# Attention jobs of a graph network: key, query and feed-forward products as three fp32r products of high and low parts

## The diff under test

The 128x512 key products (12), the query products but for the first tile of the first block (11), and the feed-forward products but for the last (11) are no longer one plain 32-bit product each. Each becomes three fp32r products, high by high, high by low and low by high part. For this the weights are split once, at the start of the first attention block. The attention result (bank 6), `y_stage` and the queries' tile of `plane_y` are split for each job by a copy on ScalarE and a subtraction on VectorE; the subtraction of the attention result takes the place of the copy to `sum_stage`. The value products stay as they are. The diff:

```diff
--- before.py
+++ after.py
@@ -143,6 +143,10 @@
         probs_all = at("probs", 96, PROBS * HEADS * TW)
         probs = [probs_all[:, s * HEADS * TW:(s + 1) * HEADS * TW] for s in range(PROBS)]
 
+        fixed_hi, fixed_lo = at("fixed_hi", 140, 6 * P, F32R), at("fixed_lo", 143, 6 * P, F32R)
+        att_hi, att_lo = at("att_hi", 128, TW, F32R), at("att_lo", 130, TW, F32R)
+        y_hi, y_lo = at("y_hi", 132, TW, F32R), at("y_lo", 134, TW, F32R)
+
         y_rows = at("y_rows", 0, N)
 
         unit_hi, unit_lo = at("unit_hi", 12, N, F32R), at("unit_lo", 24, N, F32R)
@@ -183,6 +187,8 @@
         side_ready, side_done = sem("side_ready"), sem("side_done")
         relu_kept, k_hi_kept, q_hi_kept = sem("relu_kept"), sem("k_hi_kept"), sem("q_hi_kept")
         y_squared = sem("y_squared")
+        fixed_hi_kept, fixed_lo_kept, att_hi_kept = sem("fixed_hi_kept"), sem("fixed_lo_kept"), sem("att_hi_kept")
+        y_hi_kept, y_lo_kept = sem("y_hi_kept"), sem("y_lo_kept")
 
         y_out, x_again = sem("y_out"), sem("x_again")
         fl_kept, unit_staged, unit_hi_kept = sem("fl_kept"), sem("unit_staged"), sem("unit_hi_kept")
@@ -227,6 +233,17 @@
 
         last_f = job_f(1, TILES - 1) - 1
         last_side = last_f + 3
+
+        KEYS, QUERIES, FEEDS = range(3)
+
+        def fixed(parts, what, b):
+            return parts[:, (LAYERS * what + b) * P:(LAYERS * what + b + 1) * P]
+
+        def y_split(b, t, queries):
+
+            if b == 0:
+                return 2 * t + queries
+            return 2 * TILES + (t + 1 if t else queries)
 
         block = ctx.enter_context(nc.Block())
 
@@ -615,17 +632,46 @@
                         tanh_done, 1)
                     after(g)
 
+            def fixed_hi_of(what, src):
+                copy(fixed_hi[:, LAYERS * what * P:LAYERS * (what + 1) * P], src[:, :]).then_inc(fixed_hi_kept, 1)
+
+            def att_hi_of(b, tau):
+                act.wait_ge(probs_used, PROBS + BLOCKS * (TILES * b + 1) + tau * BLOCKS)
+                copy(att_hi[:, :], bank(6)).then_inc(att_hi_kept, 1)
+
+            def y_hi_of(job):
+                act.wait_ge(side_done, job + 1)
+                copy(y_hi[:, :], y_stage[:, :]).then_inc(y_hi_kept, 1)
+
+            def query_y_hi_of(t, job):
+
+                act.wait_ge(side_done, job)
+                copy(y_hi[:, :], plane_y[:, tile(t)]).then_inc(y_hi_kept, 1)
+
+            act.wait_ge(loaded, 16 * 8)
             for b in range(LAYERS):
                 def first(g):
                     f = last_tile[b]
+                    if b == 0 and g == 3:
+                        fixed_hi_of(KEYS, wk_s)
+                        fixed_hi_of(QUERIES, wq_s)
+                        fixed_hi_of(FEEDS, ffn_s)
+                    if b == 0 and g == 13:
+                        y_hi_of(f + 2)
+                    if b == 1 and g == 3:
+                        att_hi_of(0, TILES - 1)
+                    if b == 1 and g == 9:
+                        y_hi_of(f)
                     if b == 0 and g == 7:
                         last_gate_of(f)
                     if b == 0 and g == 15:
                         k_hi_of(0, TILES - 1, f + 3)
+                        query_y_hi_of(1, f + 3)
                     if b == 1 and g == 7:
                         relu_of(0, TILES - 1, f)
                     if b == 1 and g == 15:
                         k_hi_of(1, TILES - 1, f + 1)
+                        query_y_hi_of(1, f + 1)
                     if g == 19:
                         q_hi_of(q_hi[:, TW:2 * TW], second_q[b], bank(7))
 
@@ -635,10 +681,17 @@
                     f = job_f(b, t - 1)
 
                     def later(g):
+                        if g == 3:
+                            att_hi_of(b, t - 1)
                         if g == 7:
                             relu_of(b, t - 1, f)
+                        if b == 0 and g == 9:
+                            y_hi_of(f)
                         if b == 0 and g == 15:
                             k_hi_of(1, t - 1, f + 1)
+                            query_y_hi_of(0 if isinstance(t, int) else t + 1, f + 1)
+                        if b == 1 and g == 11 and not isinstance(t, int):
+                            query_y_hi_of(t + 1, f + 1)
                         if b == 1 and g == 19:
                             unit_hi_of(t - 1, f + 2)
                         if g == 19 and not isinstance(t, int):
@@ -950,7 +1003,19 @@
                                    start=(g == 0), stop=(g == BLOCKS - 1))
                 mm.then_inc(probs_used, 1)
 
+            def split_job(what, b, hi, lo):
+                w_hi, w_lo = fixed(fixed_hi, what, b), fixed(fixed_lo, what, b)
+                pe.matmul(bank(7), w_hi, hi[:, :], start=True, stop=False)
+                pe.matmul(bank(7), w_hi, lo[:, :], start=False, stop=False)
+                pe.matmul(bank(7), w_lo, hi[:, :], start=False, stop=True).then_inc(side_ready, 1)
+
             def feed(b, tau, job):
+                pe.wait_ge(att_kept, CREDIT + TILES * b + tau + 1)
+                pe.wait_ge(side_done, job)
+                pe.wait_ge(fixed_lo_kept, 3)
+                split_job(FEEDS, b, att_hi, att_lo)
+
+            def last_feed(b, tau, job):
                 pe.wait_ge(att_kept, CREDIT + TILES * b + tau + 1)
                 pe.wait_ge(side_done, job)
                 pe.matmul(bank(7), ffn_s[:, b * P:(b + 1) * P], sum_stage[:, :], start=True, stop=True).then_inc(
@@ -971,9 +1036,11 @@
                 pe.matmul(bank(7), wh_s[:, 2 * P:3 * P], plane_x[:, N - TW:N], start=True, stop=True).then_inc(
                     side_ready, 1)
 
-            def keys(b, job):
+            def keys(b, t, job):
                 pe.wait_ge(side_done, job)
-                pe.matmul(bank(7), wk_s[:, b * P:(b + 1) * P], y_stage[:, :], start=True, stop=True).then_inc(side_ready, 1)
+                pe.wait_ge(fixed_lo_kept, 3)
+                pe.wait_ge(y_lo_kept, y_split(0 if t else b, t, 0) + 1)
+                split_job(KEYS, b, y_hi, y_lo)
 
             def values(b, job):
                 pe.wait_ge(side_done, job)
@@ -984,8 +1051,8 @@
 
             def queries(b, t, job):
                 pe.wait_ge(side_done, job)
-                pe.matmul(bank(7), wq_s[:, b * P:(b + 1) * P], plane_y[:, tile(t)], start=True, stop=True).then_inc(
-                    side_ready, 1)
+                pe.wait_ge(y_lo_kept, (y_split(b, t - 1, 1) if t else y_split(0, TILES - 1, 1)) + 1)
+                split_job(QUERIES, b, y_hi, y_lo)
 
             def y_to_rows(job):
                 pe.wait_ge(side_done, job)
@@ -1038,13 +1105,13 @@
                     if b == 0 and k == 1:
                         last_f1(f + 1)
                     if k == 2:
-                        keys(b, f + (3 if b == 0 else 1))
+                        keys(b, t, f + (3 if b == 0 else 1))
                     if k == 3:
                         values(b, f + (4 if b == 0 else 2))
                 else:
                     f = job_f(b, t - 1)
                     if b == 0 and k == 2:
-                        keys(1, f + 1)
+                        keys(1, t, f + 1)
                     if b == 1 and k == 2:
                         y_to_rows(f + 1)
                     if b == 0 and k == 3:
@@ -1082,7 +1149,7 @@
                     pe.matmul(dst, hi, unit_lo[:, nodes], start=False, stop=False)
                     pe.matmul(dst, lo, unit_hi[:, nodes], start=False, stop=True).then_inc(cos_ready, 1)
 
-            feed(1, TILES - 1, last_f)
+            last_feed(1, TILES - 1, last_f)
 
             pe.wait_ge(tanh_done, SLOTS + LAYERS * TILES * BLOCKS)
             cosines(0, range(2))
@@ -1291,6 +1358,19 @@
                 dve.wait_ge(probs_used, PROBS + BLOCKS * (TILES * b + 1) + tau * BLOCKS)
                 copy(sum_stage[:, :], bank(6)).then_inc(att_kept, 1)
 
+            def fixed_lo_of(what, src):
+                part = slice(LAYERS * what * P, LAYERS * (what + 1) * P)
+                dve.wait_ge(fixed_hi_kept, what + 1)
+                sub(fixed_lo[:, part], src[:, :], fixed_hi[:, part]).then_inc(fixed_lo_kept, 1)
+
+            def att_lo_of(b, tau):
+                dve.wait_ge(att_hi_kept, TILES * b + tau + 1)
+                sub(att_lo[:, :], bank(6), att_hi[:, :]).then_inc(att_kept, 1)
+
+            def y_lo_of(src, n):
+                dve.wait_ge(y_hi_kept, n + 1)
+                sub(y_lo[:, :], src, y_hi[:, :]).then_inc(y_lo_kept, 1)
+
             def y_of(b, tau):
                 dve.wait_ge(relu_kept, TILES * b + tau + 1)
                 dve.tensor_tensor(out=y_stage[:, :], in0=plane_y[:, tile(tau)], in1=relu_stage[:, :],
@@ -1335,6 +1415,9 @@
             for b in range(LAYERS):
                 f = last_tile[b]
                 if b == 0:
+                    fixed_lo_of(KEYS, wk_s)
+                    fixed_lo_of(QUERIES, wq_s)
+                    fixed_lo_of(FEEDS, ffn_s)
 
                     dve.wait_ge(side_ready, f + 2)
```

(11 more changed lines are left out.)

## The computation

```python
for b in range(2):                      # BLOCKS
    q = split_heads(x @ wq[b].T)        # 2 heads of 64
    k = split_heads(x @ wk[b].T)
    v = split_heads(x @ wv[b].T)
    score = jnp.tanh(jnp.einsum('hnd,hmd->hnm', q, k))
    att = jnp.einsum('hnm,hmd->hnd', score, v)
    att = att.transpose(1, 0, 2).reshape(N, H)
    x = x + jax.nn.relu(att @ ffn_w[b].T + ffn_b[b])
```

## The kernel as it stood

| | |
|---|---|
| time, median of 3 runs | 1284.4 us (1283.73 to 1285.46) |
| profiled execution | 1285.82 us, span 1284.1 us, mean granted TensorE clock 0.986 |
| TensorE busy (share of the span) | 1247.5 us (97%) |
| ScalarE busy | 822.0 us (64%) |
| VectorE busy | 697.4 us (54%) |
| tanh, L614, ScalarE, 128x1024, x288 | mean 1031 ns |
| weighing, L947, TensorE, x1152 | 262.8 us busy |
| scores, L940, TensorE, x1728 in three groups | 122.9, 114.4 and 113.9 us busy |
| copy to `cos_rows`, L506, ScalarE, 128x512 out of PSUM | mean 597 ns |
| PSUM to SBUF copy to `sum_stage`, L1188, VectorE, 128x512 | mean 692 ns |

### One profiled run, no edit

How to read it: one execution, slowest core, us unless ns; L and a number is a source line. 1 busy time by engine, 2 the same in 40 slices (tenths; PEclk the granted TensorE clock), 3 DMA queues, 4 the chain that set the end, 5 groups by cost and what they waited for, 6 DMA issues and landing times.

```text
span 1284.1 us, 17611 instructions
## 1 busy us (share of the span) xinstructions
PE 1247.5 (97%) x6030; PEld 787.4 (61%) x6030; DVE 697.4 (54%) x805; ACT 822.0 (64%) x945; POOL 168.1 (13%) x190
## 2 busy tenths in 40 slices
PE   9999999999999999999998699999899999999995
PEld 8777744445454444444445455654787878888774
DVE  4887600000000001110116999997788989888996
ACT  4676655555555555656565777784677777777773
POOL 0211000000000000000001444575200000000332
PEclk9999999999999999999998899999999999999998
DMA  6988400000000100000004255558688899998992
GB/s 242 348 288 278 159 1 1 1 1 1 1 1 4 47 1 9 9 9 1 9 9 145 91 156 172 172 156 254 207 279 308 307 314 335 335 330 315 322 318 107
DMA packets 66167, 193.93 MB, mean 151 GB/s; under 512 B 7424, under 2 KB 11264, under 8 KB 65984
## 3 DMA queue, kind: packets, MB, share of 16 engines
q1 hardware_dynamic: 62112, 184.51, 41.9%
q0 software_dynamic: 2704, 6.03, 1.6%
q10 hardware_dynamic: 1296, 2.62, 0.6%
HBM read 189.99 MB, written 3.15 MB: 150 GB/s over the span
## 4 chain that ended last, share of the span: by engine, by line
PE 88%; DVE 5%; DMA 2%; POOL 1%; issue 1%; ACT 1%; POOLq 0%; DVEq 0%; SPq 0%; ACTq 0%
PE ps L947 20%; PE ps L940 17%; PE ps L798 9%; PE ps L796 9%; PE ps L797 9%; PE ps L809 6%; PE ps L1081 2%; PE ps L1083 2%; PE ps L1082 2%; DVE top_i L1451 1%; DVE top_v L1447 1%; PE ps L827 1%; DMA raw_front<-in_adj_t 1%; PE ps L956 1%; DMA raw_cheb<-in_adj_t 1%
## 5 line engine op out<-in xcount | busy, mean ns | idle before, releaser
L614 ACT ACTIVATE probs<-ps 128x1024 f32<-128x1024 f32 x288 | 271.5, 1031 | 150.1 <-PE ps L940 150.1
L1192 DVE TENSOR_TENSOR lo_cheb<-raw_cheb,hi_cheb 128x1024 fp32r<-128x1024 f32 x216 | 261.3, 1237 | 37.1 <-ACT hi_cheb L506 33.1
L506 ACT ACTIVATE hi_cheb<-raw_cheb 128x1024 fp32r<-128x1024 f32 x216 | 226.6, 1058 | 74.5 <-PE ps L798 57.6
L947 PE MATMUL ps<-probs,v_rows 128*64 128x512 f32 x1152 | 262.8, 598 | 0.0
L947 PEld LDWEIGHTS ps<-probs,v_rows 128*64 128x64 f32 x1152 | 76.3, 136 | 149.5 <-issue 124.4
L940 PE MATMUL ps<-q_hi,k_hi 64*128 64x512 f32 x576 | 122.9, 421 | 0.0
L796 PE MATMUL ps<-hi_cheb,a_hi 128*128 128x512 f32 x288 | 118.3, 411 | 0.0
L940 PE MATMUL ps<-q_hi,k_lo 64*128 64x512 f32 x576 | 114.4, 390 | 0.0
L940 PE MATMUL ps<-q_lo,k_hi 64*128 64x512 f32 x576 | 113.9, 390 | 0.0
L798 PE MATMUL ps<-hi_cheb,a_lo 128*128 128x512 f32 x288 | 112.7, 391 | 0.0
L797 PE MATMUL ps<-lo_cheb,a_hi 128*128 128x512 f32 x288 | 112.4, 390 | 0.0
(11 more groups left out here) (166 smaller groups left out, 1827.3 us busy)
## 6 DMA issues: line engine op xcount, KB each, us to landing
raw_cheb<-in_adj_t SPq DMA_DIRECT2D x264, 512.0 KB, 5.1
raw_front<-in_adj_t SPq DMA_DIRECT2D x72, 512.0 KB, 5.1
adj_kept<-in_adj_t SPq DMA_DIRECT2D x6, 512.0 KB, 10.5
x_rows_s<-in_x_rows SPq DMA_DIRECT2D x6, 256.0 KB, 4.5
plane_x<-in_x_cols SPq DMA_DIRECT2D x6, 256.0 KB, 6.0
plane_x<-in_x_rows ACTq DMA_DIRECT2D x1, 1536.0 KB, 6.4
y_scratch<-y_rows SPq DMA_DIRECT2D x6, 256.0 KB, 2.3
out_rows<-out_stage POOLq DMA_DIRECT2D x5, 256.0 KB, 4.5
```

The costliest lines, as they stand in the source:

```text
L506: return act.activation(dst, src, ACT.Copy)
L614: act.activation(probs[g % PROBS], ps[:, HEADS * s * TW:HEADS * (s + 1) * TW], ACT.Tanh).then_inc(tanh_done, 1)
L947: mm = pe.matmul(bank(6)[h * DH:(h + 1) * DH, :], v_rows[b][:, g * P + h * DH:g * P + (h + 1) * DH], probs[g % PROBS][:, h * TW:(h + 1) * TW],
L1192: return dve.tensor_tensor(out=dst, in0=a, in1=b.bitcast(F32), op=ALU.subtract)
```

## On the chip

Change in run time: -0.25%.

| | before | after |
|---|---|---|
| time, median of 19 runs each | 1285.46 us (1283.73 to 1287.32) | 1283.13 us (1280.62 to 1283.92) |
| ratio after / before | | 0.9975, 95% interval 0.9968 to 0.9981 |
| span of the profiled execution | 1284.1 us | 1281.9 us |
| attention stage (first tanh to first cosine product) | 522.07 us | 519.34 us |
| rest of the span behind it | 603.45 us | 603.50 us |

The kernel is faster by 0.25%, about 3.2 us by the ratio (2.4 to 4.1 us); the two medians differ by 2.3 us. That is a fifth to a quarter of the 12.2 us that were forecast, and outside the range. The traces have the gain in the attention stage, 522.07 - 519.34 = 2.73 us; the stages behind it just start earlier. The spans differ by only 2.2 us, as the stage starts 0.46 us later in the trace of the kernel after (159.06 against 158.60 us).

A forecast was written before the change was run, and what follows sets the result against it. The prediction took TensorE to bound the attention stage: 1284.4 us, less 12.7 us for the jobs, plus 0.5 us for the first tile, gave 1272.2 us, range 1270.3 to 1276.0 us.

The forecast's parts named there:

- the saving of a job: Attention stage: a plain product holds TensorE 1.05 or 1.06 us, three fp32r products 0.68 us, leaving 0.37 us a job.
- the treatment of the changeover: At a job's edges: switching between plain and fp32r costs about 0.11 us, paid once before and after the change, dropping out.
- The number of jobs: Attention stage: 11 feed-forward, 12 key and 11 query products, 34 in all; 34 x 0.37 = 12.7 us saved.
- The cost in the first tile: First tile: three weight copies in a row before tanh 4, on which score 7 waits, put at 0.5 us.
- TensorE sets the pace of the stage: Attention stage: TensorE busy all 160.00 us from 450 to 610; time taken from it comes off the end one for one.
- The copies on ScalarE and the subtractions on VectorE: Attention stage: 33 copies of about 0.6 us and 22 more subtractions of 0.7 us net; both engines have room.
- The forecast's way to a slower end: Scores waiting for tanh: 36 ScalarE copies of 0.6 us hold TensorE up, losing 21.6 us, giving 1293.3 us; slower chance 0.03.

## Afterwards

### Why the prediction was wrong

In this section a job is one key, query or feed-forward product of 512 columns between the scores and the weighing of the attention stage; each was one plain 32-bit product and is now three fp32r products.

**The main cause: the saving of a job was 0.165 us, not 0.37 us.** The forecast took the plain product at what it holds TensorE for where it stands, 1.05 us, and the three fp32r products at what such products take in an unbroken row elsewhere, three starts of 0.227 us, 0.68 us. But 1.05 us holds about 0.2 us that have nothing to do with the kind of product: they belong to the two sides of the job, and three fp32r products pay them just the same. In the changed kernel the first of the three holds TensorE for 0.34 us, the second for 0.23 us and the third for 0.32 us, 0.89 us in all. The trace of the kernel before shows the same plain key product, into the same PSUM bank, at 0.85 us in another stage, where its neighbours fill the array as it does. Two runs confirm it. With every plain product issued twice in a row the attention stage grew by 24.88 us, 0.86 us for each of 29; with the three fp32r products issued twice it grew by 20.0 us, 0.69 us for each of 29. The true saving is the difference of these two, 0.17 us, and the tiles show it: a tile with three jobs went from 43.67 to 43.16 us (0.17 us a job), one with two from 42.70 to 42.36 us (0.17 us a job).

**The step that failed** was the treatment of the changeover. The forecast saw a gap of 0.11 us at the score behind a plain feed-forward product (0.34 in place of 0.23 us), took it for a switch between plain and fp32r products, and argued that it is paid on one side or the other and so drops out. That gap does drop out, but a further 0.2 us sat inside the 1.05 us, and they were left out on the fp32r side only. Nor is it a matter of kinds: in the changed kernel the fp32r feed-forward job and the fp32r scores behind it have the same gaps (0.32 and 0.34 us), while a plain and an fp32r product that both fill the array follow each other with no addition (0.86 + 0.23 = 1.09 us). Nor is it a matter of the PSUM bank: scores go from one slot to the next at 0.23 us (477.30 to 477.53 us in the changed kernel). What goes with the gaps at the jobs is the shape in which the array is used: 128*128 in the job, 64*128 in the scores, 128*64 in the weighing. The Trainium skill, "TensorEngine Tiling (Array Packing)", section "Key Properties" under "Tiling Modes", says: "Changing tiling mode (not just tile) drains the TensorE". The traces agree, with about 0.1 us at each side of a job. The same gap stands where no shape changes but TensorE has stood still: the score that waits 0.86 us for its tanh starts its next product 0.33 us later (164.71 to 165.04 us, rows below). No run changed the neighbours' shape and nothing else, so the two runs with doubled products show that the 0.2 us belong to the sides of a job, while their tie to the shape rests on these comparisons of places.

**The number of jobs was 29, not 34.** The forecast, and the account of the change above it, count 12 key products. The key job runs only for the last tile of the first block's keys and the six tiles of the second's, 7 times; the other five key products stand in the pass over `adj` and are untouched. The trace of the kernel before has them at 62 to 151 us, and the seven from 181 to 444 us. At the forecast price these five make 1.9 us of the miss, at the true price 0.8 us. There are also 29 copies on ScalarE and 18 additional subtractions on VectorE (three small ones of each for the weights apart), where the forecast had 33 and 22.

**The cost in the first tile was 2.2 us, not 0.5 us.** The first wait was named, but put at 0.5 us where it took 0.9 us, and a second one of 1.3 us was overlooked. The three copies of the weights take 0.92 us of ScalarE between two tanh, and the fourth score of the batch, which waits for the tanh three steps back, had no room for it. Timeline of ScalarE and TensorE, kernel after:

```profile
162.69 0.44 ACT L523 ACTIVATE fixed_hi<-wk_s 128x256 fp32r<-128x256 f32 x1
163.31 0.44 ACT L523 ACTIVATE fixed_hi<-ffn_s 128x256 fp32r<-128x256 f32 x1
163.61 3.78 ACT L631 ACTIVATE probs<-ps 128x1024 f32<-128x1024 f32 x4
164.71 0.50 PE L993 MATMUL ps<-q_hi,k_hi 64*128 64x512 f32 x2 [0.86 <-ACT probs L631]
165.04 0.40 PE L993 MATMUL ps<-q_lo,k_hi 64*128 64x512 f32 x2
```

The tanh that starts at 163.61 us is over at about 164.64 us, and the score starts 0.07 us later. The other wait is at the first key job. In this tile alone `y_stage` has to wait for products of the gate, the last of them at 178.74 us, so that its split comes just ahead of the job that needs it:

```profile
179.90 0.69 DVE L1431 TENSOR_TENSOR y_stage<-ps,relu_stage 128x512 f32<-128x512 f32 x1 [3.95 <-PE ps L1036]
182.62 0.63 ACT L523 ACTIVATE y_hi<-y_stage 128x512 fp32r<-128x512 f32 x1
183.29 0.69 DVE L1259 TENSOR_TENSOR y_lo<-y_stage,y_hi 128x512 fp32r<-128x512 f32 x1 [2.23 <-ACT y_hi L523]
184.13 0.47 PE L1008 MATMUL ps<-y_hi,fixed_hi 128*128 128x512 f32 x1 [1.28 <-DVE y_lo L1259]
```

`y_stage` is there at 180.6 us, but ScalarE makes two more tanh before its copy, at 182.62 us; the subtraction follows, and TensorE stands still for 1.28 us. With the first key job plain and the weight copies eight tanh later the first tile took 43.55 us in place of 45.65 us, and TensorE waited for nothing up to 650 us.

**The sum as measured:** 29 x 0.165 = 4.8 us won, 2.2 us lost in the first tile, 2.6 us left; the attention stage became 2.73 us shorter. The 9.5 us between the forecast 12.2 us and this stage's gain are, in this order, the five jobs too many (1.9 us at 0.37 us), the price of the other 29 (29 x 0.205 = 5.9 us) and the first tile (1.7 us); the forecast's 12.7 us for 34 x 0.37 hold 0.1 us of rounding.

**What held.** TensorE sets the pace of the stage, and what is taken from it comes off the end: the stages behind the attention took 603.45 us before and 603.50 us after. The copies on ScalarE and the subtractions on VectorE are free beyond the first tile. With all of them kept and the products plain, the tiles took about 43.65 us (three jobs) and 42.67 us (two jobs), against 43.67 and 42.70 us before the change, and the kernel 2.8 us (1.5 to 4.1 us) more than before; that is the first tile's loss and leaves no room for a hold-up at each job. The forecast's way to a slower end, 0.6 us lost at each copy, did not come about.

### What to carry to other kernels

When one product is to be replaced by several of another kind, take both prices from places with the same neighbours, or take off what the sides of the job cost: a start-to-start time in the middle of other work holds the gaps of its sides, one from an unbroken row doesn't. By the prices measured here, three fp32r products in a row of their kind take a fifth less than a plain one (0.69 against 0.86 us). A job saves no more than these 0.17 us, so that one wait of 1.3 us eats almost eight of them. Look at the first turn of a loop by itself: there the slack that the steady turns have may be missing, and one-time work such as the split of weights belongs where the engine would otherwise stand idle.

### What the runs showed of the hardware

A full-array product between products that use half of the array costs TensorE about 0.2 us on top of its own time, 0.1 us at each side, whether it is plain 32-bit (1.055 us against 0.857 us) or fp32r (0.89 us against 0.69 us). That the gap goes with the change of shape is read from comparisons of places in the traces; no run changed the shape alone. A start after a standstill has the same first gap at one shape (0.33 us to the next product in place of 0.23 us). A change between plain and fp32r at one shape costs nothing that shows. At the full granted clock 512 columns took 0.857 us plain and 0.227 us fp32r.
